# Combine weights from a transposed copy of the slots' logits, and attention 1 with 128-row score products and pairs of heads in one PSUM region

**Profiler page.** The page is one execution under the profiler, slowest core; times in us unless marked ns, Lnnn a source line. Parts: engine busy times, 40 slices in busy tenths (PEclk is TensorE's granted clock), DMA queues, the critical chain, the costliest instruction groups (busy, mean ns, idle before and its releaser), DMA issues.

```text
span 220.2 us, 4023 instructions; the slowest of 8 cores (213.4 to 220.2 us)
## 1 busy us (share of the span) xinstructions
PE 201.4 (91%) x1428; PEld 183.1 (83%) x1428; DVE 151.7 (69%) x327; ACT 132.1 (60%) x317; POOL 66.3 (30%) x70
## 2 busy tenths in 40 slices
PE   7989899998879999999999999199989999998984
PEld 7979799896769999999999999194667799987973
DVE  1737999746765447887766780786697869876774
ACT  2345733544146679976776662818468999876081
POOL 8590000900023300033113316060836466650000
PEclk9999999999999999999999999769999999999998
DMA  5678998040290003989999999965000000000001
GB/s 117 163 249 150 238 375 301 18 48 0 89 271 24 0 3 128 250 266 180 292 307 295 271 232 298 230 110 109 0 3 1 1 0 3 0 0 3 0 1 51
DMA packets 9174, 27.96 MB, mean 127 GB/s; under 512 B 2242, under 2 KB 5890, under 8 KB 6530
## 3 DMA queue, kind: packets, MB, share of 16 engines
q1 hardware_dynamic: 5698, 23.70, 35.3%
q0 software_dynamic: 2560, 3.15, 11.0%
q10 hardware_dynamic: 896, 0.85, 1.4%
HBM read 25.33 MB, written 0.26 MB: 116 GB/s over the span
## 4 chain that ended last, share of the span: by engine, by line
PE 63%; DVE 23%; issue 7%; ACT 4%; POOL 2%; DVEq 0%; ACTq 0%; POOLq 0%
PE bank L453 29%; PE bank L755 11%; PE bank L474 4%; DVE x L1249 3%; PE bank L707 3%; PE bank L575 3%; PE bank L783 2%; DVE prob_lo L385 2%; PE bank L353 2%; DVE xn L1256 2%; POOL ex L397 1%; DVE q L385 1%; DVE x L1236 1%; PE bank L652 1%; PE bank L598 1%
## 5 line engine op out<-in xcount | busy, mean ns | idle before, releaser
L453 PE MATMUL bank<-slots_sb,ring 128*128 128x128 f32 x256 | 29.9, 275 | 0.0
L453 PEld LDWEIGHTS bank<-slots_sb,ring 128*128 128x128 f32 x256 | 29.3, 192 | 0.0
L397 POOL TENSOR_TENSOR ex<-ex,row_inv 128x512 f32<-128x512 f32 x20 | 20.8, 1040 | 23.5 <-DVE row_inv L382 23.4
L755 PE MATMUL bank<-w_s,h_s 128*128 128x256 f32 x192 | 26.9, 300 | 0.4 <-issue 0.4
L755 PEld LDWEIGHTS bank<-w_s,h_s 128*128 128x128 f32 x192 | 25.4, 206 | 0.8 <-issue 0.8
L388 POOL TENSOR_TENSOR eo_s<-eo_raw,eo_s 128x256 fp32r<-128x256 f32 x7 | 8.3, 1179 | 52.6 <-ACT eo_s L1091 52.6
L364 ACT ACTIVATE ex<-bank,neg_max 128x256 f32<-128x256 f32 x40 | 18.6, 470 | 7.0 <-DVE neg_max L376 6.9
L1080 ACT ACTIVATE ex<-bank,b_sb 128x128 f32<-128x128 f32 x64 | 18.0, 382 | 6.3 <-PE bank L453 6.3
L385 DVE TENSOR_TENSOR w_s<-ring,w_s 128x1024 fp32r<-128x1024 f32 x16 | 19.4, 1219 | 0.7
L376 DVE TENSOR_REDUCE neg_max<-bank 128x2 f32<-128x512 f32 x20 | 13.8, 691 | 8.2 <-PE bank L843 5.2
L1038 ACT ACTIVATE w_s<-ring 128x1024 fp32r<-128x1024 f32 x16 | 16.8, 1067 | 3.7 <-PE bank L755 3.7
(11 more groups left out here) (214 smaller groups left out, 489.3 us busy)
## 6 DMA issues: line engine op xcount, KB each, us to landing
ring<-in_w SPq DMA_DIRECT2D x16, 1024.0 KB, 11.9
k_both<-k POOLq DMA_DIRECT2D x8, 256.0 KB, 5.9
kv_raw<-in_w_kv SPq DMA_DIRECT2D x2, 768.0 KB, 13.1
slot_raw<-in_slots SPq DMA_DIRECT2D x1, 1024.0 KB, 4.9
b_sb<-in_b POOLq DMA_DIRECT2D x8, 128.0 KB, 8.0
ring<-in_w_q SPq DMA_DIRECT2D x1, 1024.0 KB, 17.1
ring<-in_w_out SPq DMA_DIRECT2D x1, 1024.0 KB, 15.1
ring<-in_wf SPq DMA_DIRECT2D x1, 768.0 KB, 17.0
```

The lines of the kernel that those rows point to most:

```text
L397: nc.gpsimd.tensor_tensor(ex[:, u % 4, :, :], ex[:, u % 4, :, :], row_inv[:, u % 4, :].unsqueeze(2).to_broadcast([P, 2, N]), ALU.mult).the ...
L453: last = nc.tensor.matmul(dst, l, r, start=i == 0, stop=i == len(prods) - 1)
L755: last = nc.tensor.matmul(bank(O0 + e % 2)[:, 0:D], l, r, start=hc == 0 and i == 0, stop=hc == HT - 1 and i == 2)
```

**Timings so far.**

| | before |
|---|---|
| time, median of 3 runs | 221.78 us (221.26 to 221.83) |
| the profiled execution | 222.02 us, span 220.2 us |
| PE busy | 201.4 us (91%) |
| DVE busy | 151.7 us (69%) |
| ACT busy | 132.1 us (60%) |
| POOL busy | 66.3 us (30%) |
| one DVE subtraction 128x512, from PSUM | 690 ns |
| one DVE maximum reduction 128x512 | 691 ns |
| one ACT copy 128x512 | 597 ns |
| one ACT exp 128x256 | 470 ns |
| one POOL multiplication 128x512 | 1040 ns |

**Reference program.**

```python
def _L0_ffn_ref(x, ...):            # x: 256 tokens x 256; 8 experts x 128 slots; hidden 1024
    xn = rmsnorm(x, norm_gamma)
    sn = rmsnorm(slot_embeds, slot_norm_gamma)
    logits = jnp.einsum('bnd,esd->bnes', xn, sn)
    dispatch = jax.nn.softmax(logits, axis=1)                           # over tokens
    combine = jax.nn.softmax(logits.reshape(b, n, e * s), axis=-1)      # over slots
    slots = jnp.einsum('bnd,bnes->besd', xn, dispatch)
    h = jax.nn.gelu(jnp.einsum('besd,edh->besh', slots, w1) + b1[None, :, None, :], approximate=False)
    eo = jnp.einsum('besh,ehd->besd', h, w2) + b2[None, :, None, :]
    return jnp.einsum('bmd,bnm->bnd', eo.reshape(b, e * s, DIM), combine)

def _L1_xattn_ref(x, cond, ...):    # 256 queries, 256 keys, 16 heads of 64
    q = (x @ w_q).reshape(B, SQ, N_HEADS, D_HEAD)
    k = (cond @ w_k).reshape(B, SKV, N_HEADS, D_HEAD)
    v = (cond @ w_v).reshape(B, SKV, N_HEADS, D_HEAD)
    attn = jax.nn.softmax(jnp.einsum('bqhd,bkhd->bhqk', q, k) * scale, axis=-1)
    out = jnp.einsum('bhqk,bkhd->bqhd', attn, v).reshape(B, SQ, N_HEADS * D_HEAD)
    return out @ w_out + b_out
```

**Change tried.** Dispatch: the four `pe_logit` tasks are gone. The four groups of slot logits go to four PSUM banks, ACT copies each to SBUF (`comb`, slots on the partitions), and VectorE and ScalarE take maxima and exponentials of the softmax over tokens from that copy. For the combine weights VectorE takes the maxima over the experts elementwise, PE transposes the result, VectorE reduces it, PE spreads the negated maxima over all partitions, and VectorE adds them to `comb` before ScalarE's exp. GpSimd adds up the experts' weights and PE sums over the partitions, for the reciprocals. The weights are now in the layout that the combine product needs, so the eight `comb_transpose` are gone.

Attention 1: SyncE's queue also fills `k_low`, two copies of k lo, over the memory of `slots` and `comb`, and all score products have 128 rows. The values are stored with 64 zero columns between the two heads of a pair, so that a 128-column window holds one head and zeros for the other; both heads add into one 128x256 region of PSUM, which one instruction of ACT and one of DVE read, where two each did before.

```diff
--- before.py
+++ after.py
...
-        v1 = sb("v1", [P, 2, NT, A1], F32R)
+        v1_hi = sb("v1_hi", [P, NT, HP, 3, HD1], F32R)
...
+        with nc.sbuf_tensor("k_low", [P, H, N], F32R) as k_low:
+            pass
         slots = sb("slots_sb", [P, DT, M], F32)
-        comb = sb("comb", [P, NT, M], F32)
+        comb = sb("comb", [P, E, N], F32)
+        comb_a = xn
+        comb_b = x_in
...
+        def logit_bank(n):
+            return halves(bank((S0, S1, Y, G)[n]))
+        def unit_scores(u):
+            k = 2 * (u - U_SLOT)
+            return comb[:, k:k + 2, :] if u < U_HEAD1 else halves(bank(S0 + u % 2))
...
-        def pe_logit(pe, name):
-            t, half = int(name[5]), int(name[6])
-            dst = pe_task_begin(pe, name)
-            tt, m = slice(t * P, t * P + P), slice(half * 512, half * 512 + 512)
-            products(dst, [p for c in range(DT) for p in terms(
-                rT_hi[:, c, tt], rT_lo[:, c, tt], snT[:, 0, c, m], snT[:, 1, c, m])]).then_inc(g_ready, 1)
...
-            slot_logits(0)
-            slot_logits(1)
-            pe_logit(pe, "logit00")
-            slot_logits(2)
+            for n in range(PAIRS):
+                slot_logits(n)
             pe.wait_ge(g_lo, lo_of("kp1"))
             pe_unit_transposes(pe, U_SLOT)
-            pe_logit(pe, "logit10")
-            slot_logits(3)
             pe_unit_transposes(pe, U_SLOT + 1)
-            pe_logit(pe, "logit01")
             pe_slot_product(pe, 0)
             pe_unit_transposes(pe, U_SLOT + 2)
-            pe_logit(pe, "logit11")
+            pe_token_max(pe)
             pe_slot_product(pe, 1)
+            pe_token_spread(pe)
             pe_unit_transposes(pe, U_SLOT + 3)
+        def pe_token_max(pe):
+            pe.wait_ge(comb_max, 4)
+            for t in range(NT):
+                last = nc.tensor.transpose(halves(bank(Y))[:, 0, t * P:t * P + P], comb_b[:, 0, t * P:t * P + P], ident[:, :])
+            last.then_inc(token_T, 1)
+        def pe_token_spread(pe):
+            pe.wait_ge(cmax_ready, 1)
+            for t in range(NT):
+                last = nc.tensor.matmul(halves(bank(Y))[:, 1, t * P:t * P + P], comb_stat[:, 0, t:t + 1].to_broadcast([P, P]),
+                                        ident[:, :], start=True, stop=True)
+            last.then_inc(cbc_ready, 1)
+        def pe_token_sums(pe):
+            pe.wait_ge(comb_step, 4)
+            pe.wait_ge(cshifted, PAIRS)
+            pe.wait_ge(ones_made, 1)
+            for t in range(NT):
+                last = nc.tensor.matmul(bank(Y)[:, 2 * t:2 * t + 2], comb_b[:, 0, t * P:t * P + P], ones[:, :], start=True, stop=True)
+            last.then_inc(csum_ready, 1)
...
-            def comb_transpose(e):
-                pe.wait_ge(cexp_ready, NT)
-                if e == 0:
-                    pe.wait_ge(g_hi, hi_of("logit01"))
-                else:
-                    pe.wait_ge(ct_lo, e)
-                for t in range(NT):
-                    last = nc.tensor.transpose(bank(Y)[:, t * P:t * P + P], comb[:, t, e * S:e * S + S], ident[:, :])
-                last.then_inc(ct_ready, 1)
...
-                comb_transpose(e)
                 output(e)
                 if e > 0:
                     combine(e - 1)
+                if e == 2:
+                    pe_token_sums(pe)
...
+                        pe.wait_ge(k_low_loaded[2 * n // H], 64)
                     pe.wait_ge(exp_ready, u - 1)
-                    dst = halves(bank(S0 + u % 2))
                     for q in range(NT):
-                        nc.tensor.matmul(dst[:, q, :], q1[:, n, q * P:q * P + P], k_both[:, n, :], start=q == 0, stop=False,
-                                         skip_group_check=True)
-                    for q in range(NT):
-                        last = nc.tensor.matmul(dst[:, q, :], q1[r, n, q * P:q * P + P], k1[r, 1, p, :], start=False,
-                                                stop=q == NT - 1, skip_group_check=True)
+                        qq = slice(q * P, q * P + P)
+                        last = products(halves(bank(S0 + u % 2))[:, q, :], [
+                            (q1[:, n, qq], k_both[:, n, :]), (q1[:, n, qq], k_low[:, n, :])])
...
-                    cols = slice(p * P, p * P + P)
-                    products(halves(bank(O0 + p % 2))[:, hd % 2, :], [x for k in range(NT) for x in terms(
-                        v1[:, 0, k, cols], v1[:, 1, k, cols], prob_hi[:, hd % 2, k, :],
-                        prob_lo[:, hd % 2, k, :])]).then_inc(pv_done, 1)
+                    first = HD1 * (hd % 2)
+                    v_hi, v_lo = (v.rearrange("p t h a d -> p t h (a d)")[:, :, p, first:first + P] for v in (v1_hi, v1_lo))
+                    for k in range(NT):
+                        for i, (l, r) in enumerate(terms(v_hi[:, k, :], v_lo[:, k, :], prob_hi[:, hd % 2, k, :], prob_lo[:, hd % 2, k, :])):
+                            last = nc.tensor.matmul(bank(O0 + p % 2)[:, 0:N], l, r, start=hd % 2 == 0 and k == 0 and i == 0,
+                                                    stop=hd % 2 == 1 and k == NT - 1 and i == 2)
+                    last.then_inc(pv_done, 1)
...
+            def logit_copy(n):
+                act.wait_ge(scores_ready, U_SLOT + n + 1)
+                nc.scalar.activation(comb[:, 2 * n:2 * n + 2, :], logit_bank(n), ACT.Copy).then_inc(logit_copied, 1)
+            logit_copy(0)
+            logit_copy(1)
             act_unit_exp(act, U_SLOT)
+            logit_copy(2)
             act_unit_exp(act, U_SLOT + 1)
-            act_hi(act, "logit00")
+            logit_copy(3)
             act_unit_hi(act, U_SLOT)
             act_unit_exp(act, U_SLOT + 2)
-            act_hi(act, "logit10")
             act_unit_hi(act, U_SLOT + 1)
             act_unit_exp(act, U_SLOT + 3)
-            act_hi(act, "logit01")
             act_slots(act, 0)
             act_unit_hi(act, U_SLOT + 2)
-            act_hi(act, "logit11")
             act_slots(act, 1)
             act_unit_hi(act, U_SLOT + 3)
-            for half in range(2):
-                act_w2_hi(act, 0, half)
-            for t in range(NT):
-                act.wait_ge(cmax_ready, t + 1)
-                nc.scalar.activation(comb[:, t, :], logit[:, t, :], ACT.Exp, bias=comb_stat[:, 0, t:t + 1],
-                                     accum_out=comb_stat[:, 1, t:t + 1]).then_inc(cexp_ready, 1)
+            act_w2_hi(act, 0, 0)
+            for j in range(PAIRS):
+                act.wait_ge(cshifted, j + 1)
+                nc.scalar.activation(comb[:, 2 * j:2 * j + 2, :], comb[:, 2 * j:2 * j + 2, :], ACT.Exp).then_inc(cexp_ready, 1)
+            act_w2_hi(act, 0, 1)
...
-                nc.scalar.activation(combT[:, e % 2, 0, :], bank(Y)[:, 0:N], ACT.Copy).then_inc(ct_hi, 1)
+                nc.scalar.activation(combT[:, e % 2, 0, :], comb[:, e, :], ACT.Copy).then_inc(ct_hi, 1)
...
-            for i in range(2):
-                r = slice(HD1 * i, HD1 * i + HD1)
-                last = nc.scalar.activation(oT_hi[r, p % 2, :], halves(bank(O0 + p % 2))[r, i, :], ACT.Copy)
-            last.then_inc(oT_hi_ready, 1)
+            nc.scalar.activation(oT_hi[:, p % 2, :], bank(O0 + p % 2)[:, 0:N], ACT.Copy).then_inc(oT_hi_ready, 1)
...
+            def largest(dst, a, b):
+                nc.vector.tensor_tensor(dst, a, b, ALU.max).then_inc(comb_max, 1)
             dve_unit_max(dve, U_SLOT)
             dve_unit_max(dve, U_SLOT + 1)
+            dve_task_lo(dve, "kp2")
             dve_unit_inv(dve, U_SLOT)
-            dve_task_lo(dve, "kp2")
+            dve_unit_max(dve, U_SLOT + 2)
             dve_unit_inv(dve, U_SLOT + 1)
-            dve_unit_max(dve, U_SLOT + 2)
+            largest(comb_a[:, :, :], comb[:, 0:2, :], comb[:, 2:4, :])
+            dve_unit_max(dve, U_SLOT + 3)
             dve_unit_lo(dve, U_SLOT)
             dve_unit_inv(dve, U_SLOT + 2)
-            dve_unit_max(dve, U_SLOT + 3)
+            dve_task_lo(dve, "kp3")
+            largest(comb_b[:, :, :], comb[:, 4:6, :], comb[:, 6:8, :])
+            dve.wait_ge(comb_max, 2)
+            largest(comb_a[:, :, :], comb_a[:, :, :], comb_b[:, :, :])
+            dve_unit_inv(dve, U_SLOT + 3)
+            dve.wait_ge(comb_max, 3)
+            largest(comb_b[:, 0, :], comb_a[:, 0, :], comb_a[:, 1, :])
             dve_unit_lo(dve, U_SLOT + 1)
-            dve_task_lo(dve, "kp3")
-            dve_unit_inv(dve, U_SLOT + 3)
+            dve.wait_ge(token_T, 1)
+            nc.vector.tensor_reduce(comb_stat[:, 0, :], bank(Y)[:, 0:N].rearrange("p (t n) -> p t n", t=NT), AX.X, ALU.max,
+                                    negate=True).then_inc(cmax_ready, 1)
             dve_unit_lo(dve, U_SLOT + 2)
-            dve_unit_lo(dve, U_SLOT + 3)
-            for t in range(NT):
-                dve.wait_ge(g_hi, hi_of("logit11"))
-                nc.vector.tensor_reduce(comb_stat[:, 0, t:t + 1], logit[:, t, :], AX.X, ALU.max,
-                                        negate=True).then_inc(cmax_ready, 1)
```

(129 more changed lines are left out.)

**After the run.** Change in run time: -1.1%.

| | before | after |
|---|---|---|
| time, median | 221.78 us (221.26 to 221.83) | 219.15 us (218.67 to 219.81) |
| ratio after / before | | 0.9889, 95% interval 0.9854 to 0.9923 |
| the profiled execution | 222.02 us, span 220.2 us | 219.81 us, span 217.7 us |
| PE busy | 201.4 us | 193.0 us |
| DVE busy | 151.7 us | 155.2 us |

The change saves 2.6 us where 9.5 were forecast.

The account below looks back on a forecast made before the run. TensorE was taken to set the pace where the change acts, with DVE the new limit in dispatch. Savings of 2.5 + 1.5 + 2 + 3.5 = 9.5 us gave 212.3 us from 221.78, range 208.5 to 217.5.

Parts of the forecast that it names:

- The gap ahead of the last output product: Last expert's output product, 6.0 us gap: without transposes its first half starts about 2 us earlier; 2 us counted.
- Gains ahead of the gap: Dispatch: 2.5 us saved when expert 0 begins its output; seven experts: 0.22 us of PE transposes each, 1.5 us.
- Attention 1: Scores: four 128-row products take 0.45 us instead of 0.76, 0.3 for each of 16 heads; 3.5 us counted.
- The sum: Whole kernel: 2.5 + 1.5 + 2 + 3.5 = 9.5 us saved, so 212.3 us from 221.78.
- The way to end slower: Dispatch: longer DVE and ACT chain idles PE, its clock falls, experts begin late; about 224 us, chance of slower 0.05.

**Why the prediction was wrong.**

**What happened.** On the slowest cores the whole gain of the new combine weights is absorbed by one wait. ScalarE serves its queue in order, and the copy of the query weights w_q, needed only in attention 1, stands ahead of the gelus of the last expert. The load of w_q landed at 136.1 us in both kernels; ScalarE waited 4.9 us for it before the change and 6.2 after it, and the last output product started at 142.84 and 142.86 us. With the load left out of both kernels they took 216.5 and 212.7 us. With the copy moved one expert later and everything in place, the changed kernel took 214.3 and 214.9 us instead of 219.15. The 2.6 us that were measured come from attention 1: put alone on the kernel before, it took 218.4 us against 221.1.

**The gap ahead of the last output product (forecast 2 us, got none): the step that failed.** The prediction read that 6.0 us gap as transposes of the combine weights that wait for VectorE, took the transposes away and counted half of the rest. The transposes did wait for VectorE, but taking them away gave nothing, for two reasons. The first half of the product, which the prediction let start 2 us earlier, needed VectorE's subtraction for w2, and that ended at 142.8 us, behind the transposes' own end at 142.4, in the kernel before. And VectorE was itself only the last link: it waited 7.2 us for the gelus, those for ScalarE's copy of w_q, that for a DMA. The list of ScalarE's waits in the kernel before had the line with the DMA and 4.9 us. The prediction rested on the waits of TensorE alone. The slow 5.1 us of that product are the same wait again: TensorE stood idle ahead of it and the granted clock of the stretch fell (0.76 from 140 to 154 us); with the copy moved the product took 3.12 us.

**Gains ahead of the gap (forecast 2.5 and 1.5 us).** The prediction carried what dispatch and the saved transposes of seven experts gain through to the end. The wait for the landing took all of it: the load was issued 0.9 us earlier, but landed no earlier. The size of these terms was off as well: the lead at expert 0's output was 1.2 us, not 2.5, and it grew by 0.4 to expert 6, not 1.5. Per expert the saved transposes do show, 7.38 us from one output product to the next before and 7.17 after, but two intervals are longer instead. To expert 2 it is 7.64 us: one of VectorE's subtractions took 3.34 us instead of 0.69 while GpSimd added up the weights, and the output product waits for what VectorE does behind it. To expert 3 it is 7.60, with the new column sums (0.34 us) in TensorE's queue. I had charged the additions to no one, as GpSimd was idle (the rows stand in the last section). With the load of w_q left out of both kernels, the changed one ended its last combine product 1.5 us earlier (mean of eight cores), where the two terms add up to 4.0. Why dispatch gave 1.2 and not 2.5 I did not isolate; TensorE now stands idle in it three times by 0.4 to 1.1 us, for GpSimd's normalisation and VectorE's maxima, and ScalarE was busy for 9.97 of the 10 us from 80 to 90 us in both kernels.

**Attention 1 (forecast 3.5 us, got 2.7).** The mechanism held and the size nearly so. The four score products of a head take 0.47 us to the transposes instead of 0.76, a little under 0.3 for each of 16 heads, 4.6 us in all. The stage took 2.7 us less on cores at the full clock. With only the scores put back to 64 rows it took 43.7 us there, against 44.3 before the change and 41.65 after it, so 2.1 us come from the scores and 0.6 from the single region for a pair of heads, the relief of ScalarE and VectorE that the prediction had named. (The device time of that kernel, 221.1 us, was that of the kernel before; on four of its cores the clock fell in this stage.)

**The sum.** 9.5 us were added up from stages as if each ended on TensorE. Of the terms, 6.0 lay ahead of a wait for a DMA or in the gap that it made, and were worth nothing there, and 3.5 lay behind it and were worth 2.7. On the cores whose load came in time the spans are 213.4 and 214.0 us before and 209.4 after, and with the load left out the mean spans are 214.2 and 209.9, so even without that wait the change is worth some 4 us and the forecast was still too high.

**The way to end slower.** A fall of the clock in dispatch, for 224 us, did not come about: with idle pieces of up to 1.1 us the granted clock stayed at 1.00 from 64 to 80 us in the kernel after.

**What to carry to other kernels.**

Before adding up gains of a stage, follow its longest gap back over all engines until the releaser is no engine any more; a wait for a DMA that lands no earlier takes all that was gained before it, as it took 1.5 us here. In an in-order queue an instruction for a later stage that waits for a load belongs behind the work that is urgent now: here one such place was worth 4.6 us, more than the whole change. With eight cores and the slowest as metric, compare also the cores that did not wait: they tell what the change is worth once the wait is gone. And before a gain is shared out by device times, read the stage itself on every core with its granted clock: here that found 0.6 us that the device time hid.

**What the runs showed of the hardware.**

**Matmuls of 64 rows between matmuls of 128.** Two 64-row products of 256 columns took 0.43 us and the 128-row pair ahead of them 0.33, while two of the same kind in a row take 0.24. Giving the low part 128 rows, twice the work in the array, made a head's four products 0.29 us shorter. The Trainium skill, TensorEngine Tiling (Array Packing), section "Tiling Modes", says that changing the tiling mode, not just the tile, drains TensorE. The trace agrees with that: in the kernel before the weight loads of the last pair of 128 rows, the pair of 64 and the next group start at 180.72, 181.15 and 181.58 us, 0.43 apart, where pairs without a change of rows are 0.23 to 0.24 apart. No run here splits the drain from other causes.

**VectorE beside GpSimd.** A subtraction of VectorE on SBUF operands in the kernel before, and then the same one and two additions of GpSimd in the kernel after (timelines: start us, length us, instruction):

```profile
96.82 0.69 DVE L385 TENSOR_TENSOR h_s<-ex,h_s 128x512 fp32r<-128x512 f32 x1
```

```profile
95.60 3.34 DVE L407 TENSOR_TENSOR h_s<-ex,h_s 128x512 fp32r<-128x512 f32 x1
```

```profile
95.83 1.30 POOL L1510 TENSOR_TENSOR xn<-comb 128x512 f32<-128x512 f32 x1
97.09 1.29 POOL L1511 TENSOR_TENSOR x_in<-comb 128x512 f32<-128x512 f32 x1
```

0.69 + 1.30 + 1.29 is 3.28 us: in the kernel after VectorE's instruction is longer by nearly the whole of both GpSimd's, though it began 0.23 us ahead of the first. The Trainium skill, SBUF — State Buffer, section "Who interferes with whom", calls the port pair that the two share "an exclusive lock", and says that a VectorE instruction with two SBUF inputs contends with a GpSimd instruction that reads SBUF; this row agrees with it. The interval between two output products was 7.64 us there instead of 7.17, and the wait for w_q took that in.
